# A two-layer transformer with routed experts: attention cut into token halves, with one half's front and middle stages among the other half's steps

**Profile.** The page is one execution under the profiler, slowest core; times in us unless marked ns, Lnnn a source line. Parts: engine busy times, 40 slices in busy tenths (PEclk is TensorE's granted clock), DMA queues, the critical chain, the costliest instruction groups (busy, mean ns, idle before and its releaser), DMA issues.

```text
span 974.8 us, 14673 instructions
## 1 busy us (share of the span) xinstructions
PE 744.9 (76%) x4353; PEld 432.9 (44%) x4353; DVE 483.0 (50%) x1442; ACT 331.5 (34%) x660; POOL 307.9 (32%) x369
## 2 busy tenths in 40 slices
PE   4957999985636988989980545799997499999960
PEld 2423344244215666666660332234434345766740
DVE  3358778126502444433443685779723842244434
ACT  3513566712112222222220332266673321122211
POOL 1401111200473555545552132011120047255550
PEclk9969999995777999999996676799999599999995
DMA  2895645810355999999976079702000111599964
GB/s 83 112 126 66 178 126 149 251 37 0 104 193 149 277 260 254 261 243 255 267 189 143 0 95 124 85 12 80 13 1 31 65 55 40 143 252 243 261 156 135
DMA packets 90107, 134.43 MB, mean 138 GB/s; under 512 B 11355, under 2 KB 68554, under 8 KB 89936
## 3 DMA queue, kind: packets, MB, share of 16 engines
q1 hardware_dynamic: 59280, 101.44, 40.5%
q0 software_dynamic: 16896, 19.37, 11.6%
q10 hardware_dynamic: 13888, 13.06, 5.3%
HBM read 80.74 MB, written 40.06 MB: 124 GB/s over the span
## 4 chain that ended last, share of the span: by engine, by line
PE 35%; POOL 18%; issue 17%; DVE 13%; DMA 10%; ACT 4%; SPq 1%; ACTq 0%; POOLq 0%; DVEq 0%
POOL acc L597 13%; PE ps L722 6%; PE ps L706 6%; DVE mx L1163 6%; PE ps L783 5%; PE ps L677 5%; DMA QA<-mT 4%; PE ps L643 3%; POOL slot_rows L585 3%; DMA acc<-X,token 3%; PE ps L817 2%; POOL pause L595 2%; PE ps L624 2%; ACT X L951 2%; DMA KA<-X 2%
## 5 line engine op out<-in xcount | busy, mean ns | idle before, releaser
L1163 DVE TENSOR_REDUCE mx<-ps 128x1 f32<-128x512 f32 (+3 forms) x304 | 180.6, 655 | 74.9 <-PE ps L680 64.7
L951 ACT ACTIVATE X<-ps 128x1024 f32<-128x1024 f32 (+1 forms) x192 | 146.5, 810 | 112.4 <-PE ps L706 111.8
L597 POOL DMA_INDIRECT acc<-X,token x96 | 149.8, 1561 | 15.1 <-issue 15.0
L840 PE MATMUL ps<-X,KA 128*128 128x128 f32 x1152 | 151.1, 283 | 1.6 <-issue 0.6
L840 PEld LDWEIGHTS ps<-X,KA 128*128 128x128 f32 x1152 | 140.9, 197 | 5.0 <-issue 3.5
L677 PE MATMUL ps<-KA,QA 112*128 112x512 bf16 (+3 forms) x384 | 116.9, 356 | 17.4 <-DMA KA<-X 12.9
L574 POOL TENSOR_SCALAR_AFFINE_SELECT X<-X 128x512 f32<-128x512 f32 x64 | 40.7, 636 | 261.3 <-ACT X L951 261.3
L1366 DVE TENSOR_SCALAR X<-ps,egate 128x256 f32<-128x256 f32 x96 | 46.4, 484 | 149.1 <-DMA acc<-X,token 148.6
L706 PE MATMUL ps<-QA,KA 114*128 114x512 bf16 (+3 forms) x384 | 96.1, 337 | 26.7 <-DMA QA<-mT 23.1
L1019 ACT ACTIVATE X<-ps 128x256 f32<-128x256 f32 x96 | 36.8, 384 | 216.6 <-PE ps L828 96.3
L585 POOL DMA_INDIRECT slot_rows<-xn,slot_i x64 | 64.8, 1013 | 123.0 <-issue 73.5
(11 more groups left out here) (185 smaller groups left out, 857.6 us busy)
## 6 DMA issues: line engine op xcount, KB each, us to landing
KA<-in_ex SPq DMA_DIRECT2D x96, 512.0 KB
slot_rows<-empty SPq DMA_DIRECT2D x12, 1060.0 KB, 11.1
X<-slot_rows ACTq DMA_DIRECT2D x96, 132.5 KB
KA<-in_dn SPq DMA_DIRECT2D x64, 64.0 KB
X<-acc SPq DMA_DIRECT2D x8, 512.0 KB, 5.4
QA<-X SPq DMA_DIRECT2D x28, 128.0 KB, 7.3
KA<-X SPq DMA_DIRECT2D x28, 128.0 KB, 8.4
QA<-w_sdn SPq DMA_DIRECT2D x28, 128.0 KB, 17.5
```

Of the source, the lines that this page charges most:

```text
L597: pool.indirect_dma_start(out=acc[L][r % 2], out_offset=bass.IndirectOffsetOnAxis(ap=token[:, r:r + 1], axis=0), in_=erows[:, r % 2, :], i ...
L840: mm = pe.matmul(ps[:, 2 + r % 2, m * P:(m + 1) * P], w_ex[:, r, col:col + P], rowsT[:, r % 2, k, :], start=(k == 0), stop=(k == KD - 1))
L951: nc.scalar.activation(probs[:, st % PB, 2 * p:2 * p + 2, off:CH], ps[:, 4 + 2 * p:6 + 2 * p, off:CH], ACT.Exp, scale=SCALE).then_inc(S(f" ...
L1163: v.tensor_reduce(mx[:, part, i, h0:h0 + nh], ps[:, n % RB, 0:nh * w].rearrange("p (h w) -> p h w", h=nh), AX.X, ALU.max)\
```

**Old kernel.**

- time, median of 3 runs: 971.81 us (971.47 to 975.05)
- the profiled execution's own time: 976.86 us
- span of the profiled execution: 974.8 us
- busy PE, DVE, ACT, POOL: 744.9, 483.0, 331.5, 307.9 us
- chain that ended last, by engine: PE 35%, POOL 18%, issue 17%, DVE 13%, DMA 10%, ACT 4%

**Computes.**

```python
x = L0_attn_x                                   # (1, 1024, 256)
x = x + layernorm(L0_attn(layernorm(x)))
x = x + layernorm(L0_ffn(layernorm(x)))
x = x + layernorm(L1_attn(layernorm(x)))
x = x + layernorm(L1_ffn(layernorm(x)))

# attention, 16 heads of 16; layer 0 has biases, layer 1 rotates q and k (rope)
scores = einsum('bhtd,bhsd->bhts', q, k) * scale
probs = softmax(scores + causal)
y = einsum('bhts,bhsd->bhtd', probs, v) @ Wo

# experts: 32, top 4 of the router's logits, inner width 192 (layer 0) and 176 (layer 1)
out = sum over the 4 chosen e: gate_e * ((silu(x @ Wg[e]) * (x @ Wu[e])) @ Wd[e])
out = out + shared expert (inner width 192 in layer 0, 704 in layer 1)
```

**Modification.** The attention's order becomes token half by token half: the four groups of heads for the first 512 queries, then the four for the second 512. The front of the second half (projections, parts, V) is issued among the maxima of the first group, and the middle of the first half (output projection, norms, router, top 4) among steps 32 to 44 of 48. Only one pair of q and k buffers and one set of parts is kept, for half the tokens; so the second half's parts wait for the first half's copies, and the copies of a DMA have 128 partitions of 1 KB where they had 64 of 2 KB. All transposes, projections, maxima, the router and the shared expert's down products share one ring of three PSUM banks. For groups 0 and 3 the maxima aren't sent into QA by DMA; a second matmul with a selecting matrix adds them to the scores. The shared expert's up products use the score banks. Sums, norms and output stores work half by half too. The clearing of layer 1's slots moves from layer 0's attention to layer 1's.

```diff
+GROUPS = [(c, g) for c in range(NC) for g in range(NG)]
+BLOCKS = (tuple(range(TPC)), tuple(b for x in range(TPC) for b in (x, TPC + x)))
+STEPS = [(n, b) for n, (c, _) in enumerate(GROUPS) for b in BLOCKS[c]]
+SUMMED_ROWS = (0, 3)
+BEYOND = 2
+LEAD = 3
+MIDDLE = {32: ("yt0", "yt1"), 33: ("oproj0",), 34: ("oproj1",), 36: ("stA",), 37: ("nA",), 38: ("stB",),
+          40: ("xnorm",), 41: ("ft0", "ft1"), 43: ("router",), 44: ("topk",)}
...
+def front(L):
+    if L == 0:
+        out = [("ln", 0), ("norm", 0), ("ln", 1), ("xt", 0, 0), ("xt", 0, 1), ("norm", 1),
+               ("proj", 0, 0, 0), ("proj", 0, 0, 1), ("part", 0, 0, 0), ("proj", 0, 1, 0), ("part", 0, 0, 1),
+               ("proj", 0, 1, 1), ("part", 0, 1, 0), ("vpair", 0, 0), ("part", 0, 1, 1),
+               ("xt", 1, 0), ("xt", 1, 1), ("vpair", 0, 1)]
+        rest = [("proj", 1, 0, 0), ("proj", 1, 0, 1), ("part", 1, 0, 0), ("proj", 1, 1, 0), ("part", 1, 0, 1),
+                ("proj", 1, 1, 1), ("part", 1, 1, 0), ("vpair", 1, 0), ("part", 1, 1, 1), ("vpair", 1, 1)]
...
+def schedule(L):
...
+    points = [(0, need[0])] + [(FIRST[n] - LEAD, need[n]) for n in range(TPC, NGR)]
...
+    out += rest[:2]
+    rest = rest[2:]
+    while at < need[0]:
+        out.append(stream[at])
+        at += 1
+        if rest:
+            out.append(rest.pop(0))
+    out += rest
+    for st in range(NSTEP + 2):
...
+        out += [middle(0, x) for x in MIDDLE.get(st, ())]
+    out.append(("turn", NGR - 1))
+    return out + [middle(1, x) if isinstance(x, str) else x for x in back(L)]
...
+        qkf = w_sgu[:, :, :].rearrange("p k n -> p (k n)")[:, 0:4 * CH].rearrange("p (m j t) -> p m j t", m=KD, j=2)
+        parts = X[:, 7168:10240].bitcast(BF16).rearrange("p (m j r t) -> p m j r t", m=KD, j=2, r=PARTS)
...
+                                sp.dma_start(dst[DH * r:DH * (r + 1), HM * m:HM * (m + 1), t], parts[:, m, j, part, :])\
+                                  .then_inc(S(f"qa_rows{L}_{m}"), 16)
...
+                copies(0, 0)
+                copies(0, 1)
+                for n in range(TPC - 1):
+                    rows_out(n)
+                copies(1, 0)
+                copies(1, 1)
+                rows_out(TPC - 1)
...
+                def bank_of(x):
+                    n = UNIT_NO[L][x]
+                    if n >= RB:
+                        y = UNITS[L][n - RB]
+                        pe.wait_ge(S(f"{empties(L, y)}_out{L}"), OUT_NO[L][y])
+                    return n % RB
...
+                        mm = pe.matmul(dst, KA[0:rows_n, h, b * P:(b + 1) * P],
+                                       QA[0:rows_n, h, c * CH + off:(c + 1) * CH], start=True, stop=not summed)
+                        if summed:
+                            mm = pe.matmul(dst, sel[:, 2 * p + x, :], mT[:, n % 2, off:CH], start=False, stop=True)
...
+                        if p == 0 and c == 1:
+                            act.wait_ge(S(f"qa_rows{L}_{m}"), 16 * 2 * NPROD)
```

More of the change, by code:

```diff
@@ new lines, in back @@
+def back(L):
+    if L == 0:
+        return ["yt0", "yt1", "oproj0", "oproj1", ("up", 0), "stA", ("up", 1), "nA", ("silu", 0), "stB", ("mult", 0),
+                ("silu", 1), "xnorm", ("mult", 1), "ft0", "ft1", "router", "topk", ("gates",),
+                ("counts",), ("ranks",), ("up", 2), ("begins",), ("up", 3), ("slots",), ("silu", 2), ("silu", 3),
+                ("mult", 2), ("mult", 3)] + [("down", i) for i in range(NT)]
+    out = ["yt0", "yt1", "oproj0", "oproj1", ("up", 0), ("up", 1), "stA", "nA", ("silu", 0), ("silu", 1), "stB",
+           ("mult", 0), ("mult", 1), ("up", 2), "xnorm", ("silu", 2), ("up", 3), "ft0", "ft1", "router", ("mult", 2),
+           "topk", ("silu", 3), ("gates",), ("mult", 3), ("up", 4), ("ranks",), ("up", 5), ("slots",)]
+    for u in range(4, 2 * (SFULL[1] + 1)):
+        if u >= 6:
+            out.append(("up", u))
+        out += [("silu", u), ("mult", u)]
+        if u >= 7 and u - 7 < TPC:
+            out.append(("down", u - 7))
+    return out + [("down", i) for i in range(TPC, NT)]
@@ new lines, in schedule, with reach @@
+def schedule(L):
+    out, rest = front(L)
+    stream, need, cost = [], [], []
+    units = [[("max", n, u) for u in range(len(MAX_UNITS[c]))] for n, (c, _) in enumerate(GROUPS)]
+    for n in range(NGR):
+        stream += units[n][BEYOND if n else 0:]
+        nxt = units[n + 1][:BEYOND] if n + 1 < NGR else []
+        stream += nxt + [("rows", n)]
+        need.append(len(stream))
+    for x in stream:
+        cost.append((cost[-1] if cost else 0) + (MAX_UNITS[GROUPS[x[1]][0]][x[2]][5] + 128 if x[0] == "max" else 0))
+    points = [(0, need[0])] + [(FIRST[n] - LEAD, need[n]) for n in range(TPC, NGR)]
+    def reach(st):
+        if st >= points[-1][0]:
+            return len(stream)
+        (s0, a), (s1, b) = next((x, y) for x, y in zip(points, points[1:]) if x[0] <= st < y[0])
+        to = cost[a - 1] + (cost[b - 1] - cost[a - 1]) * (st + 1 - s0) / (s1 - s0)
+        return max(a, sum(x <= to for x in cost))
+    at = 0
+    out += rest[:2]
[7 more added lines that the diff above has]
+    for st in range(NSTEP + 2):
+        more = stream[at:max(at, reach(st))]
+        at += len(more)
+        n = STEPS[st][0] if st < NSTEP else NGR
+        if n and st == FIRST[n] + 3:
+            more.append(("turn", n - 1))
@@ L142, in schedule @@
         for p in range(2):
-            if st < last:
+            if st < NSTEP:
                 out.append(("score", st, p))
@@ L149, in schedule @@
         out += more
[L150 to L166, removed]
@@ new lines, in schedule, with empties @@
+    out.append(("turn", NGR - 1))
+    return out + [middle(1, x) if isinstance(x, str) else x for x in back(L)]
+SCHEDULE = [schedule(L) for L in range(2)]
+EMPTIES = {"max": "dve", "rows": "act", "turn": "dve", "proj": "act", "vpair": "act", "oproj": "act", "router": "dve",
+           "counts": "dve", "ranks": "dve", "begins": "dve"}
+def empties(L, x):
+    if x[0] in ("xt", "yt", "ft"):
+        return ("act", "dve")[x[2]]
+    return ("act", "dve")[L] if x[0] == "down" else EMPTIES.get(x[0])
@@ new lines, with number @@
+UNITS = [[x for x in SCHEDULE[L] if empties(L, x)] for L in range(2)]
+UNIT_NO = [{x: n for n, x in enumerate(UNITS[L])} for L in range(2)]
+OUT_NO = [{x: sum(empties(L, y) == empties(L, x) for y in UNITS[L][:n + 1]) for n, x in enumerate(UNITS[L])}
+          for L in range(2)]
+def number(kind, keep=lambda L, x: True):
+    return [{x: n for n, x in enumerate(y for y in SCHEDULE[L] if y[0] == kind and keep(L, y))} for L in range(2)]
+PROJ_NO, PART_NO, ROPE_NO = number("proj"), number("part"), number("rope")
@@ new lines, in taker @@
+def taker(x):
+    return "dve" if x[1] == 0 and x[2] == 0 else "pool"
+TAKEN_NO = {who: number("part", lambda L, x, who=who: taker(x) == who) for who in ("dve", "pool")}
+NPART = {who: [len(TAKEN_NO[who][L]) for L in range(2)] for who in TAKEN_NO}
+SCALES = [("ln", "stA", "stB"), ("sumA", "sumS", "sumB", "stA", "stB")]
+SCALE_ITEMS = [(L, x) for L in range(2) for x in SCHEDULE[L] if x[0] in SCALES[L]]
+SCALED = {x: n + 1 for n, x in enumerate(SCALE_ITEMS)}
+NORM_TILES = [{"norm": TPC // 2, "nA": TPC, "xnorm": TPC // 2}, {"norm": TPC // 2, "sumN": TPC, "nA": TPC, "xnorm": TPC}]
@@ L218, in S, with left, max_rows, take_part @@
             return sems[name]
[L220 to L225, removed]
+        def left(L, c, m, p, j):
+            x = ("part", c, m, p)
+            who = taker(x)
+            return S(f"left_{who}"), 2 * (NPART[who][0] * L + TAKEN_NO[who][L][x]) + j + 1
+        def max_rows(eng, L, n):
+            c, g = GROUPS[n]
             for j in range(NSH):
                 eng.dma_start(QA[KQ + j:KQ + j + 1, HG * g:HG * (g + 1), c * CH:(c + 1) * CH],
[L228 to L236, removed]
+                              mT[HG * j:HG * (j + 1), n % 2, :]).then_inc(S(f"max_rows{L}_{n % 2}"), 16)
+        def take_part(eng, L, x):
+            _, c, m, p = x
+            for j in range(2):
+                eng.wait_ge(S(f"part{L}"), 2 * PART_NO[L][x] + j + 1)
+                q = qkf[:, m, j, :]
+                eng.tensor_tensor(parts[:, m, j, 2, :] if p else q, q, parts[:, m, j, p, :], ALU.subtract)\
+                   .then_inc(left(L, c, m, p, j)[0], 1)
         def sb(name, shape, dt=F32):
@@ L434, in _ @@
[L434 to L452, removed]
-                    if L == 0 and g >= 1:
-                        for i in range(g - 1, sum(TILES) // 8, NG - 1):
-                            empty_slots(*((0, 8 * i) if 8 * i < TILES[0] else (1, 8 * i - TILES[0])))
@@ new lines, in copies @@
+                def copies(c, m):
+                    t = slice(c * CH, (c + 1) * CH)
+                    for part in range(PARTS):
+                        for j, (dst, those) in enumerate(((QA, Q_PARTS), (KA, K_PARTS))):
+                            if part < 2:
```

(247 more changed lines are left out.)

912 lines of the change are left out of this document (384 added, 528 removed).

**Forecast.** The prediction saw two limits taking turns: TensorE full inside the attention, serial chains around it. Gains of 10 + 14 + 17 + 12 + 2 = 55 us gave 917 us, with 885 to 950 holding it 8 times in 10.

**Effect.** Change in run time: +5.9%.

The changed kernel is slower: 1036.05 us, median of 10 runs (1022.37 to 1046.1), against 973.47 us before; the ratio is 1.059, 95% interval 1.0535 to 1.0644. Two of the ten runs (1043.06 and 1046.1 us) fell into a slower state; the ratio goes by the other eight, whose median is 1030.98 us, and the gains of the experiments are counted from that. The forecast was 917 us.

What follows compares the result with a forecast made beforehand.

Steps and rivals of the forecast that it cites:

- The attention ends 10 us earlier in layer 0 and 17 in layer 1: Attention of both layers: halving the tokens shortens the serial chains around it, so it ends 10 and 17 us earlier.
- The added maxima cost 6 us of TensorE a layer: Inside the attention: adding maxima by matmul gives TensorE an estimated 6 us more per layer, in a stretch already full.
- The first half's middle costs 8 us of TensorE a layer: Inside the attention: the first half's middle gives TensorE an estimated 8 us more per layer, in a stretch already full.
- The second half's parts wait on one buffer until the first half's copies have drained: Inside the attention: the second half's parts wait for the buffer, with ScalarE in order behind them; no separate size given.
- Layer 0's first maximum comes 15 us earlier, layer 1's 25: Ahead of the attention: shorter chains bring the first maximum some 15 us earlier in layer 0, some 25 in layer 1.
- 14 and 12 us off the middles, 2 off the end: Behind attention: 14 us off layer 0's norms, router and slots, 12 off layer 1's middle, 2 by halving last sums.
- The strongest way to slower: Attention steps: three-bank ring, in-order ScalarE and VectorE, late copies cost some 35 us a layer, giving 987; slower 0.08.
- The sum itself: Whole kernel: gains of 10, 14, 17, 12 and 2 us sum to 55, giving 917 us.

**Why the prediction was wrong.**

The main cause of the loss is among the attention's steps, where TensorE is the limit. From first to last exponent they went from 129.1 to 177.2 us in layer 0 and from 132.7 to 172.2 in layer 1, 88 us together, against about 27 won everywhere else. Two placements made most of that. With the second ("select") matmul, which adds the maxima in two groups, taken out alone, the ratio to the kernel before fell from 1.059 to 1.0309 (some 28 us); with the rows of maxima alone taken out of SyncE's queue, where they held up the second half's copies, to 1.0347 (some 27 us). With both out the kernel took 990.12 us and the steps 139.3 and 136.9 us; a wait of 13.8 us for the first group's rows then stood ahead of layer 0's first exponent, which came 14.6 us later. With the first half's middle taken out of the steps as well they took 123.9 and 123.4 us, less than before the change.

- **Forecast: The attention ends 10 us earlier in layer 0 and 17 in layer 1.** This failed: the last exponent came 49.6 us later in layer 0, and in layer 1 the way from the sums to it was 31.1 us longer. Between the two traces these two terms hold 108 of the 115 us of the miss.
- **Forecast: The added maxima cost 6 us of TensorE a layer.** It was foreseen that they cost TensorE time; the term was too small by its size, and it left the clock out. At a clock of 1.00 a group of heads took 14.3 us with its 16 select matmuls and 9.3 without: 0.31 us each, some 10 us a layer. A select over 8 rows took 0.21 us for 256 columns, and the score behind it 0.21 in place of 0.11. What else they cost is the clock: in each layer it stood at 0.50 (1.2 GHz) for some 17 us in the first such group and for 10 to 17 in the other, while TensorE was nearly always busy; the same group took 18.1 us at a mean clock of 0.73. Without selects that last group was at 1.00 in both layers of the four kernels that had none. But of 16 groups with selects in three kernels 10 ran at 0.50 for some 10 us or more and 6 at 1.00, the last group of the half both ways within one kernel. So the matmul alone doesn't explain the clock; what does, in a stage with next to no idle time, stays open.
- **Forecast: The first half's middle costs 8 us of TensorE a layer.** Too small as well: issued behind the steps instead, it left them 15.4 and 13.5 us shorter.
- **Forecast: The second half's parts wait on one buffer until the first half's copies have drained.** The wait was foreseen; two more stood behind it. SyncE sends in order, and the rows of groups 1 and 2 stood ahead of the second half's copies: SyncE waited 45.4 us at a row, and TensorE then 14.9 us for the copies, with no matmul from 100 to 112 us. The granted clock fell from 1.00 to 0.50 in that wait, was 0.50 still in the window of the first matmuls (112 to 118) and 0.96 in the next. The page "TensorE: Matmul & The Clock Gate" of the Trainium skill, section "What's actually happening", calls the slow clock the state at rest and says that activity lifts it; the rows of this wait agree, those of the groups with selects at 0.50 don't.
- **Forecast: Layer 0's first maximum comes 15 us earlier, layer 1's 25.** They came 4 us (41.5 against 45.6 us) and 11 us earlier, and the first exponent 1.5 us later and 8.4 us earlier. The second half's front stood ahead of step 0, and ScalarE waited there for the first half's copies. Issued among steps 0 to 4, in the kernel with both taken out, it let the first exponent start at 56.9 instead of 84.2 us and took the time from 990.12 to 976.16 us.
- **Forecast: 14 and 12 us off the middles, 2 off the end.** Near for the middles, 11.5 and 8.9 us; the end gave 0.5. Moved behind the steps, the first half's middle made the kernel with both taken out 36 us slower.
- **Forecast: The strongest way to slower: one ring of three banks and in-order engines at each norm and top-4, and the late copies, some 35 us a layer.** Given a chance of 0.08, it was right in part: the steps grew by 48.1 and 39.5 us, the late copies were one cause, and the 15.4 and 13.5 us of the middle, with its norms and top-4, are another, though it saves more behind the steps than it costs among them. It didn't name the select matmuls, and no run varied the ring alone.
- **The sum itself.** With the three placements mended (selects, queue, front of the second half) the kernel still took 976.16 us, 1.0062 (1.0026 to 1.0098) of the one before. In its profiled run the chains outside the steps are some 52 us shorter than before, and the steps take 158.6 and 156.5 us, 53 us more. The work moved in sits on an engine that was full: TensorE is busy 752.2 us there and 744.9 before. The prediction counted the chains' gain nearly whole and the steps' price at a fraction.

What stays open: how much of those 53 us is work of TensorE and how much the waits left (9.0 us for copies and 17.9 us for rows over both layers), and whether a second buffer for the parts would take them away; that wasn't tried.

**What to carry to other kernels.**

Work that is moved off a serial chain into a stage where one engine is full has its price there (here 15.4 and 13.5 us for a half's middle, 19.3 and 19.6 for a half's front); price it by that engine's rows, and a small matmul by what it takes and what it adds to its neighbours, not by how few rows it has. When the order of work changes, walk through every in-order queue, the DMA issuing one too: whatever is issued behind a wait starts no earlier than that wait ends. A transfer that is needed soon should be issued ahead of bulk copies: from another queue, among them, it took 11.83 us here, and 1.73 ahead of them.

**What the runs showed of the hardware.**

Rows of maxima of 4 KB a DMA, issued from ScalarE's queue while SyncE's copies kept the DMA share at 1.16, kept TensorE waiting 13.8 us. The Trainium skill's first page, "Trainium Kernel Development and Optimization", section "Key Constraints", says that DMAs of all these queues run on the same 16 DMA engines and interleave, so that a second queue saves only issue time; this wait agrees.

Matmuls that alternate between 112 and 8 rows took longer than either needs alone: at a clock of 1.00 a score of 256 columns took 0.11 us behind a matmul of 112 rows and 0.21 behind a select of 8.

A busy TensorE isn't always given its fast clock. With the rows of maxima sent from ScalarE's queue, layer 0's last group of heads with the first half's queries, which has select matmuls, fell from 1.00 to 0.50 at about 128 us, some 2 us after a gap of 1 us without a matmul, and stayed there some 17 us though busy 6.00 us of 6; in the same kernel's layer 1, with the same order of steps and the same gap, it kept 1.00 throughout. With select matmuls in all four groups it was the other way round: 1.00 in layer 0, a fall to 0.50 in layer 1.
